# Wide attention: folding the key projection into the query weights, and writing the batch loop out

### What is the reference?

```python
def _L2_xattn_ref(query, key, value, Wq, bq, Wk, bk, scale_factor, dropout_p):
    q = jnp.einsum('bld,ed->ble', query, Wq) + bq
    k = jnp.einsum('bld,ed->ble', key, Wk) + bk
    scores = jnp.einsum('bqd,bkd->bqk', q, k) / jnp.float32(scale_factor)
    attn = jax.nn.softmax(scores, axis=-1)
    return jnp.einsum('bqk,bkd->bqd', attn, value)

x = x + _L2_xattn_ref(_layernorm(x, axis=-1), ctx_1024, ctx_1024, L2_xattn_Wq, L2_xattn_bq, L2_xattn_Wk, L2_xattn_bk, 32, 0)
```

### What does the change do?

The diff makes the weights once, at the start of the stage: both weight matrices are transposed on TensorE, their product wqk = Wq^T Wk is formed, and the query tile qT becomes x wqk plus a bias q_bias = Wk^T bq. The scores are then taken straight against the raw transposed context ctxT; kT and its four projections per batch are gone. The key bias adds the same number to all the scores of one query. It is computed per query (k_shift = Wq^T bk, two one-column products per batch, plus shift0) and is subtracted and added again where the negated maximum is scaled, so that DVE has three small operations per tile there and had two. ACT keeps the queries (256 columns) and the shift (2 columns) once per batch. The buffer ctxT is released by the scores and no longer by the projection. The loop is replaced by 16 batches written out.

```diff
-    NPROJ = 5
+    NPROJ = 2
+    NFOLD = 6
-        kT = [sc.sb(f"kT{u}", [D, S2]) for u in range(2)]
+        wkT, wqT, wqk = (sc.sb(n, [D, D]) for n in ("wkT", "wqT", "wqk"))
+        bq_rows = sc.sb("bq_rows", [D, P])
+        q_bias, k_shift, shift0 = (sc.sb(n, [P, 1]) for n in ("q_bias", "k_shift", "shift0"))
+        shift = sc.sb("shift", [P, 2, QT])
...
         def run(engine, emit):
-            with engine.Fori(0, B // 2 - 1) as r:
-                for u in range(2):
-                    emit(Count(r, 2, u), u, True, True)
-            emit(Count(None, 0, B - 2), 0, True, False)
-            emit(Count(None, 0, B - 1), 1, False, False)
+            for b in range(B):
+                emit(Count(None, 0, b), b % 2, b < B - 1, b < B - 2)
...
                 if after:
-                    own_wait(sp, proj, (b + 1) * NPROJ, passed)
+                    own_wait(sp, scored, (b + 1) * 8, passed)
                     sp.dma_start(ctxT[u][:, :], A["ctxT"][(b + 2).v]).then_inc(t_loaded[u], 16)
...
                 if k == 0:
-                    wait(pe, t_loaded[u], b.half() * 16 + 16)
-                wait(pe, proj_kept, b * NPROJ + k)
-                if k < 4:
-                    at, width = K_COLS[k]
-                    nc.tensor.matmul(p_ps[:, 0:width], wk[:, :], ctxT[u][:, at:at + width],
+                    wait(pe, proj_kept, b * NPROJ)
+                    nc.tensor.matmul(p_ps[:, 0:S], wqk[:, :], XT[:, bass.ds((b * S).v, S)],
                                      start=True, stop=True).then_inc(proj, 1)
                 else:
-                    nc.tensor.matmul(p_ps[:, 0:S], wq[:, :], XT[:, bass.ds((b * S).v, S)],
-                                     start=True, stop=True).then_inc(proj, 1)
+                    for q in range(QT):
+                        last = nc.tensor.matmul(p_ps[:, S + q:S + q + 1], XT[:, (b * S + q * P).v:(b * S + q * P).v + P],
+                                                k_shift[:, :], start=True, stop=True)
+                    last.then_inc(proj, 1)
+
+            def fold():
+
+                nc.tensor.transpose(s_ps[0][:, 0:D], wq[:, :], R["ident"][:, :]).then_inc(folded, 1)
+                nc.tensor.transpose(s_ps[1][:, 0:D], wk[:, :], R["ident"][:, :]).then_inc(folded, 1)
+                pe.wait_ge(fold_kept, 3)
+                nc.tensor.matmul(s_ps[2][:, 0:D], wqT[:, :], wkT[:, :], start=True, stop=True).then_inc(folded, 1)
+                nc.tensor.matmul(s_ps[3][:, 0:1], wkT[:, :], bq[:, :], start=True, stop=True)
+                nc.tensor.matmul(s_ps[3][:, 1:2], wqT[:, :], bk[:, :], start=True, stop=True)
+                nc.tensor.matmul(s_ps[3][:, 2:3], bq_rows[:, :], bk[:, :], start=True, stop=True).then_inc(folded, 1)
+                pe.wait_ge(fold_kept, NFOLD + 1)
 
             def scores(n, u, qt):
 
+                if qt == 0:
+                    wait(pe, t_loaded[u], n.half().half() * 16 + 16)
...
-                    nc.tensor.matmul(s_ps[j][:, 0:width], qT[u][:, qt * P:(qt + 1) * P], kT[u][:, at:at + width],
+                    nc.tensor.matmul(s_ps[j][:, 0:width], qT[u][:, qt * P:(qt + 1) * P], ctxT[u][:, at:at + width],
...
-                        if nxt and qt == 0:
+                        if nxt and qt == 0 and g < NPROJ:
                             project(b + 1, 1 - u, g)
-                    if nxt and qt == 0:
-                        project(b + 1, 1 - u, 4)
...
             pe.wait_ge(w_loaded, 4 * 16)
+            fold()
...
-            def keep_projection(b, u, k):
-                wait(act, proj, b * NPROJ + (k + 1))
-                if k < 4:
-                    at, width = K_COLS[k]
-
-                    nc.scalar.activation(kT[u][:, at:at + width], p_ps[:, 0:width], ACT.Identity, bias=bk[:, 0:1])\
-                      .then_inc(proj_kept, 1)
-                else:
-                    nc.scalar.activation(qT[u][:, :], p_ps[:, 0:S], ACT.Identity, bias=bq[:, 0:1])\
-                      .then_inc(proj_kept, 1)
+            def keep_projection(b, u):
+                wait(act, proj, (b + 1) * NPROJ)
+                nc.scalar.activation(qT[u][:, :], p_ps[:, 0:S], ACT.Identity, bias=q_bias[:, 0:1])
+                nc.scalar.activation(shift[:, u, :], p_ps[:, S:S + QT], ACT.Identity, bias=shift0[:, 0:1])\
+                  .then_inc(proj_kept, NPROJ)
...
-                        if nxt and qt == 0:
-                            keep_projection(b + 1, 1 - u, g)
-                    if nxt and qt == 0:
-                        keep_projection(b + 1, 1 - u, 4)
+                        if nxt and qt == 0 and g == 1:
+                            keep_projection(b + 1, 1 - u)
...
-                wait(dve, negated, n * 2 + 1)
-                nc.vector.tensor_scalar(negm[:, qt, 1:2], negm[:, qt, 0:1], SCALE, None, ALU.mult).then_inc(negated, 1)
+                if qt == 0:
+                    wait(dve, proj_kept, (n.half() + 1) * NPROJ)
+                wait(dve, negated, n * 3 + 1)
+                nc.vector.tensor_tensor(negm[:, qt, 2:3], negm[:, qt, 0:1], shift[:, u, qt:qt + 1],
+                                        ALU.subtract).then_inc(negated, 1)
+                wait(dve, negated, n * 3 + 2)
+                nc.vector.tensor_scalar(negm[:, qt, 1:2], negm[:, qt, 2:3], shift[:, u, qt:qt + 1], SCALE,
+                                        ALU.add, ALU.mult).then_inc(negated, 1)
...
+            dve.wait_ge(w_loaded, 4 * 16)
+            nc.vector.tensor_copy(bq_rows[:, :], bq[:, 0:1].broadcast_to([D, P])).then_inc(fold_kept, 1)
+            for k, (dst, src) in enumerate(((wqT, s_ps[0]), (wkT, s_ps[1]), (wqk, s_ps[2]))):
+                dve.wait_ge(folded, k + 1)
+                nc.vector.tensor_copy(dst[:, :], src[:, 0:D]).then_inc(fold_kept, 1)
+            dve.wait_ge(folded, 4)
+            for k, dst in enumerate((q_bias, k_shift, shift0)):
+                nc.vector.tensor_copy(dst[:, :], s_ps[3][:, k:k + 1]).then_inc(fold_kept, 1)
```

More of the change, by code:

```diff
@@ L2055, in wide_attention_stage @@
         mpart = sc.sb("mpart", [P, 2, 4])
-        negm = sc.sb("negm", [P, 2, 2])
+        negm = sc.sb("negm", [P, 2, 3])
         rl = sc.sb("rl", [P, 2])
@@ L2061, in wide_attention_stage @@
         p_ps = sc.ps("p_ps", [P, 512])
-        w_loaded, ones_set = sc.sem("w_loaded"), sc.sem("ones_set")
+        w_loaded, ones_set, folded, fold_kept = (sc.sem(n) for n in ("w_loaded", "ones_set", "folded", "fold_kept"))
         t_loaded = [sc.sem(f"t_loaded{u}") for u in range(2)]
@@ L2165, in _ @@
         def _(act):
-            def keep_projection(b, u, k):
-                wait(act, proj, b * NPROJ + (k + 1))
-                if k < 4:
-                    at, width = K_COLS[k]
-                    nc.scalar.activation(kT[u][:, at:at + width], p_ps[:, 0:width], ACT.Identity, bias=bk[:, 0:1])\
-                      .then_inc(proj_kept, 1)
-                else:
-                    nc.scalar.activation(qT[u][:, :], p_ps[:, 0:S], ACT.Identity, bias=bq[:, 0:1])\
-                      .then_inc(proj_kept, 1)
+            def keep_projection(b, u):
[3 more added lines that the diff above has]
+                  .then_inc(proj_kept, NPROJ)
             def exp(n, qt):
-                wait(act, negated, n * 2 + 2)
+                wait(act, negated, n * 3 + 3)
                 for j, (at, width) in enumerate(K_COLS):
@@ L2191, in emit @@
                                                  .rearrange("p (t q) -> p t q", q=P), ACT.Copy).then_inc(kept_a, 1)
-                        if nxt and qt == 0:
-                            keep_projection(b + 1, 1 - u, g)
-                    if nxt and qt == 0:
-                        keep_projection(b + 1, 1 - u, 4)
+                        if nxt and qt == 0 and g == 1:
+                            keep_projection(b + 1, 1 - u)
                     if qt == 0 or nxt:
                         exp(n + 1, 1 - qt)
-            act.wait_ge(w_loaded, 4 * 16)
             first = Count(None, 0, 0)
-            for k in range(NPROJ):
-                keep_projection(first, 0, k)
+            act.wait_ge(fold_kept, NFOLD + 1)
+            keep_projection(first, 0)
             exp(first, 0)
@@ L2207, in _, with maximum @@
         def _(dve):
-            def maximum(n, qt):
+            def maximum(n, u, qt):
                 for j, (at, width) in enumerate(K_COLS):
@@ L2211, in maximum @@
                     if j == 0:
-                        wait(dve, negated, (n - 1) * 2)
+                        wait(dve, negated, (n - 1) * 3)
                     last = nc.vector.reduce_max(mpart[:, qt, j:j + 1], s_ps[j][:, 0:width], AX.X).then_inc(maxed, 1)
@@ L2224, in emit @@
                     if qt == 0 or nxt:
-                        maximum(n + 1, 1 - qt)
+                        maximum(n + 1, u if qt == 0 else 1 - u, 1 - qt)
                     for g in (1, 3):
@@ L2236, in emit @@
                                                    op0=ALU.mult, op1=ALU.add).then_inc(added, 1)
```

(4 more changed lines are left out.)

### Where does the old version spend its time?

The page is one execution under the profiler, slowest core; times in us unless marked ns, Lnnn a source line. Parts: engine busy times, 40 slices in busy tenths (PEclk is TensorE's granted clock), DMA queues, the critical chain, the costliest instruction groups (busy, mean ns, idle before and its releaser), DMA issues. The chain is left out here.

```text
span 5858.5 us, 126679 instructions
## 1 busy us (share of the span) xinstructions
PE 4655.3 (79%) x47659; PEld 2592.5 (44%) x47786; DVE 3493.2 (60%) x9656; ACT 3085.7 (53%) x5792; POOL 1316.2 (22%) x903
## 2 busy tenths in 40 slices
PE   3899999994874799999935885534999999999856
PEld 1333333331221698889835564321333333434324
DVE  5888888873565344444422333025877777777648
ACT  1688888884773233333313443111566666666654
POOL 0111111101660100000035001343444443434112
PEclk6899999996885899999957897765899999999965
DMA  4444444410102322222114221214544444454100
GB/s 107 86 86 86 86 86 86 86 38 21 45 28 76 82 69 64 66 68 64 50 59 121 84 80 31 78 52 121 134 116 104 117 98 118 113 114 115 35 4 14
DMA packets 351099, 452.53 MB, mean 77 GB/s; under 512 B 32104, under 2 KB 270608, under 8 KB 350560
## 3 DMA queue, kind: packets, MB, share of 16 engines
q1 hardware_dynamic: 324720, 354.85, 25.7%
q0 software_dynamic: 25856, 90.29, 5.7%
HBM read 308.40 MB, written 124.05 MB: 74 GB/s over the span
## 5 line engine op out<-in xcount | busy, mean ns | idle before, releaser
L678 ACT ACTIVATE L_at_E<-L_at_ring 128x512 f32<-128x512 f32 (+1 forms) x3328 | 1805.5, 594 | 710.7 <-PE L_at_ring L834 667.6
L743 DVE CUSTOM_DVE_ANT_0 L_at_junk<-L_at_mx,L_at_MB 128x401 bf16<-128x401 f32 x2048 | 1058.6, 574 | 360.4 <-PE L_at_mx L890 321.4
L867 PE MATMUL L_at_o<-L_at_E,L_at_V 128*9 128x256 f32 x13312 | 1051.4, 387 | 19.9 <-issue 11.9
L748 DVE TENSOR_REDUCE L_at_mpart<-L_at_mx 128x2 f32<-128x802 f32 x1024 | 967.9, 989 | 165.3 <-PE L_at_mx L884 157.9
L2816 PE MATMUL L_at_c_ps<-L_at_band,L_at_A 128*128 128x129 f32 x6144 | 741.0, 277 | 15.5 <-issue 14.1
L834 PE MATMUL L_at_ring<-L_at_QE,L_at_K 50*64 50x256 bf16 (+2 forms) x9728 | 678.6, 275 | 73.0 <-issue 26.8
L2816 PEld LDWEIGHTS L_at_c_ps<-L_at_band,L_at_A 128*128 128x128 f32 x6144 | 713.3, 193 | 38.6 <-DVE L_at_mx L2969 18.1
L834 PEld LDWEIGHTS L_at_ring<-L_at_QE,L_at_K 50*64 50x64 bf16 (+2 forms) x9728 | 337.4, 105 | 472.9 <-ACT L_at_E L678 245.5
L2969 DVE CUSTOM_DVE_ANT_0 L_at_E<-L_at_c_ps,L_at_neg 128x256 f32<-128x256 f32 x512 | 197.0, 422 | 482.0 <-PE L_at_c_ps L2816 480.3
L890 PE MATMUL L_at_mx<-L_at_K,L_at_QE 48*64 48x401 bf16 x4096 | 425.4, 359 | 55.4 <-DMA L_at_QE<-L_qs 36.5
L2921 ACT ACTIVATE L_at_ET<-L_at_t_ps 128x512 f32<-128x512 f32 x256 | 153.0, 598 | 579.8 <-PE L_at_t_ps L2829 579.8
(11 more groups left out here) (443 smaller groups left out, 6489.3 us busy)
## 6 DMA issues: line engine op xcount, KB each, us to landing
L_ks<-L_at_kpart SPq DMA_DIRECT2D x192, 400.2 KB, 4.6
L_at_K<-L_ks SPq DMA_DIRECT2D x128, 600.4 KB, 10.2
L_at_band<-L_taps SPq DMA_DIRECT2D x128, 390.0 KB, 3.4
L_at_ctx<-in_ctxT_dram SPq DMA_DIRECT2D x32, 800.5 KB, 4.6
L_at_mask_in<-in_mask_dram POOLq DMA_DIRECT2D x32, 800.5 KB, 9.0
L_at_mask_in<-in_maskT_dram POOLq DMA_DIRECT2D x32, 768.0 KB, 6.3
L2a_at_ctxT<-in_ctxT_dram SPq DMA_DIRECT2D x16, 800.5 KB, 6.0
L_qs<-L_q_part SPq DMA_DIRECT2D x96, 128.0 KB
```

What stands on the lines that cost most here:

```text
L678: nc.scalar.activation(E[slot % NE_BUF][0:rows, g, :, :], bank(slot, "s", g)[0:rows, :].rearrange("p (e q) -> p e q", e=2), ACT.Exp, scale ...
L743: nc.vector.tensor_tensor_reduce(out=junk[:, 2 * (k % 2) + g, :], in0=mx_ps[k % 2][:, g, 0:CH], in1=MB[1 - s.u][:, qt, at:at + CH], scale= ...
L748: nc.vector.tensor_reduce(mpart[:, p // HALF, :, col, j], mx_ps[k % 2][:, :, 0:CH], axis=AX.X, op=ALU.max).then_inc(top_done, 1)
L867: last = nc.tensor.matmul(o_ps[32 * k:32 * k + HD + 1, 0:S], V[u][0:rows, t, 4 * quad + k, :], E[slot % NE_BUF][0:rows, k % 2, k // 2, :], ...
```

### How fast was the old version?

| what | before |
|---|---|
| median of 3 runs | 5864.07 us |
| profiled execution's own time | 5860.57 us |
| its span | 5858.5 us |
| mean granted TensorE clock | 0.877 |
| PE busy | 4655.3 us (79%) |
| DVE busy | 3493.2 us (60%) |
| ACT busy | 3085.7 us (53%) |

### What was predicted before the run?

The prediction took TensorE to bound the stage: 3.9 us in each of 15 batches (58 us) plus 3 us at the start made 61 us, so 5864 - 61 = 5803 us, with 5793 to 5819 us 8 times in 10.

### Faster or slower?

Faster: a run takes 1.4% less time than it did.

The changed kernel takes 5777.89 us (median of 4 runs, 5772.6 to 5794.48) against 5860.9 us (median of 4 runs, 5852.97 to 5871.3): a ratio of 0.9856, 95% interval 0.9838 to 0.9874, that is 74 to 95 us faster.

A forecast was written before the change was run, and what follows sets the result against it.

The forecast's parts named there:

- TensorE sets the batch, with almost no idle time: Attention stage: TensorE's scores, transposes and context products follow one another almost without idle time; the other engines wait for it.
- the first half would be 9.0 us: Batch's first half, 13.05 us before: 7.80 plus query projection 0.69 plus 0.5 for two one-column products; gain 4.05 us.
- VectorE's additional operation costs 0.1 to 0.2 us a batch: Small VectorE operation before a copy the transposes wait for: estimated to give back 0.1 to 0.2 us per batch.
- straight-line code costs little: Batch loop written out: little cost, since batch 14, already written out, takes 20.67 us, no longer than one in the loop.
- The rival: Code for 16 batches arrives too slowly: stall over 61 us, some 4.3 in each of 14 batches, 5866 us or above; slower 0.02.
- 3.9 us a batch: Net gain in each of the 15 batches that project a following one: 3.9 x 15 = 58 us.
- the start gains 3 us: Stage start: the fold, a chain of small TensorE and VectorE steps, can use the 8.14 us context wait; 3 us gained.
- the 61 forecast: Whole gain forecast, 58 us from the batches and 3 us at the stage's start: 5864 - 61 = 5803 us.

### Why was the prediction too cautious?

**The main cause of the gain.** The medians lie 83.0 us apart, and 77.6 us went, from trace to trace, in the wide attention stage. There a batch fell from 20.85 to 16.15 us, which is 70 us in all, and the start of the stage gave most of the rest. A batch has two halves, and it is the first, which also prepares the next batch, that fell, from 13.05 to 8.14 us. The larger part of what went there is not TensorE's work on the four key products but the chain around them: all went through one PSUM tile, so each product waited until ScalarE had copied the one before. With the chain alone put back (one-column products, the copies and the waits) the query projection, which stands behind them, came 2.70 us later in each batch; with the products alone put back (full size, no copies, no waits) 1.84 us later; with both, in the kernel before with its loop written out, 4.55 us later. The sum of the two is 4.54 us.

The Trainium skill, "Perfetto Trace Analysis", section "Optimizing Tensor Performance", says that independent products should rotate through different PSUM banks, so that one group's copying out overlaps the next group's products. This case agrees as to the price of one tile: there a link of product and copy took 1.62 us, against 1.11 us where nothing was copied and nothing waited. No run here kept the products and gave them a second tile, so how much of the 2.70 us that alone would bring stays open.

**That TensorE sets the batch, with almost no idle time: right for the changed kernel, not for the half that shrank.** In the new first half no row of TensorE has a wait. In the old one it waited 0.25 to 0.78 us for ScalarE's copy before all but the first of the five projection products. The forecast took products and waits away together, so this did not touch its sum.

**That the first half would be 9.0 us: the step that failed.** The forecast added the query projection, 0.69 us, and 0.5 us for the shift (the key bias, two one-column products) to a second half of 7.80 us, as if each took its full time. The half took 8.14 us. Two errors are in that. The row of a product is longer than the time for which the product holds TensorE up: put behind the transposes, query projection and shift together cost 0.74 us and not 1.19. And they were priced as if they stood there, while the diff sets them between the groups of transposes, where TensorE otherwise waits for copies (0.34 and 0.22 us in the second half after); moving them there saved another 0.62 us. Much of this could be read from the trace before:

```profile
3393.21 3.07 PE L2152 MATMUL L2a_at_o_ps<-L2a_at_rows,L2a_at_ET 128*128 128x129 f32 x26
...
3399.88 0.69 DVE L2229 COPY L2a_at_ET<-L2a_at_t_ps 128x512 f32<-128x512 f32 x1
...
3400.09 0.92 PE L2137 MATMUL L2a_at_t_ps<-ident,L2a_at_E 128*128 128x128 f32 x5 [0.25 <-ACT L2a_at_ET L2190]
```

The context products start 3393.21 - 3392.68 = 0.53 us behind the query projection, whose row says 0.69 us, and in the second half TensorE waits 0.25 us between the groups of transposes (0.34 with the loop written out). Only the second wait, 0.22 us for VectorE, came with the change.

**That VectorE's additional operation costs 0.1 to 0.2 us a batch: too low.** Against the kernel before with its loop written out the second half went from 7.70 to 8.02 us. VectorE's copy of the second group of transposes starts 3380.96 - 3376.87 = 4.09 us after the scores and not 3399.88 - 3396.11 = 3.77, with three small operations and not two before it, and TensorE waits 0.22 us for it. This is read from the rows; no run took the third operation out alone.

**That straight-line code costs little: right.** The loop alone, written out, made a batch 0.19 us shorter, 2.8 us in all. The forecast put this at nothing, though its own batch 14, written out already, was 0.18 us shorter than one in the loop. The rival, a stall for code of 4.3 us a batch, did not appear in any batch.

A batch in sums: 20.85 - 0.19 (loop) - 4.55 (key products and chain) - 0.62 (the rest moved between the transposes) + 0.34 (the first half's end with the shift: 3.78 us from the query projection to the next scores, and 3.44 before) + 0.32 (second half) = 16.15 us. The terms are differences from run to run, so they close by construction. The forecast was 3.9 us a batch, the traces give 4.7: 12 us over 15 batches.

**That the start gains 3 us: too low, and the second step that failed.** From the stage's first DMA it gained 8.5 us to the first scores, 7.9 us to the second block. Four projections of 2.4 us each, at a granted clock of 0.50, went (3239.40 to 3249.00 us before), and the fold of the weights, 3.3 us, runs while the context is loaded. With the fold held back until the context was there the first scores came 3.1 us later, 12.53 us and not 9.45 after the first DMA; so 5.4 us came from the projections that went, less what fold and shift cost, and 3.1 us from the overlap. The forecast took the fold for a long chain without pricing its steps.

Together the stage gave 77.6 us, 16.6 more than the 61 forecast. The rest of the miss of 25 us lies elsewhere: the median of before is 5860.9 us with one more run, 3.2 us lower, and some 5 us fell in layers that are unchanged; one of them alone varied by up to 17 us from run to run. What moves those is not settled here.

### What carries over to other kernels?

Where products and copies alternate through one PSUM tile, price the link (product, copy, hand-over) and not the product: dropping four links of 1.62 us was worth 4.55 us, of which the products alone were 1.84. A small product set where TensorE waits for a copy was nearly free here (0.12 us for what cost 0.74 behind the same work), so ask of the place of new work which wait is there before adding its row's time. And take a TensorE product's price from how far apart the records of a block start, not from the length of one record (the query projection: 0.53 us to the next work, 0.69 us on its row).

### What did the runs show of the hardware that was not expected?

A chain that leaves TensorE idle can cost more than the work that filled it. With one-column products in place of full ones, TensorE was busy 2.73 of 4.60 us at a granted clock of 0.97, and behind that it ran at 0.50, the lower level of 1.2 GHz, for a stretch of each first half, which cost 1.7 to 3.4 us: the batch took 21.2 to 22.9 us, longer than the 20.66 us with the full products, where the granted clock over the batches was 1.00. No wait for a copy in that chain was longer than 0.69 us in the batch read. The Trainium skill, "TensorE: Matmul & The Clock Gate", Part 1, describes a gate that halves or frees the clock by how busy the engine has been; the trace agrees, with 1.00, 0.50 and 1.00 again within one batch.

The length of a TensorE record was no price here: 0.50 us for each of eight records that start 0.34 us apart. The Trainium skill, "Perfetto Trace Analysis", section "Summary: the profiler window per engine type", calls the end of a TensorE record estimated; this trace agrees, since the records overlap their followers by 0.16 us.
